# Routing scores taken from the residual sum, with mean-free sign vectors, and row placing and expert tiles issued four to six steps earlier

## The edit

The scores are made from `y`, the residual sum, and no longer from its normalised form `x1`. Normalising subtracts the row's mean and multiplies by a positive factor, so the largest score is kept if each sign vector has its own mean subtracted: two small matmuls of a matrix of ones with the signs (`sum_signs`, step 3) and one VectorE operation (`centre_signs`, step 5) make these vectors. The transposes of pair p go from step 9 after the pair's first step to 6, the copy on ScalarE from 10 (ahead of the exponents) to 6 (behind them), the scores from 11 to 7. Choosing, ranking, placing, the tables and the scatters move up by four steps, the expert tiles and their output by six. Tiles 0 and 1 use one PSUM bank for their transposes. The semaphores and the tile `x1T` get names to match; their declarations are left out below.

```diff
--- before.py
+++ after.py
@@ -65,7 +65,7 @@
 EXPERT_TILES = 39
 GROUP = 4
 CUT_GROUP = [max(g for g in range(len(GROUP_SIZES)) if GROUP_FIRST[g] < c) for c in CUTS]
-EARLY_SLOT = 72
+EARLY_SLOT = 66
 PACED = 12
 SLOTS = 150
 
@@ -162,6 +162,8 @@
         sigs = sb("sigs", [P, 2, X])
         sign_neg = sb("sign_neg", [P, 2, X])
         sign = sb("sign", [P, 2, X])
+        sign_half = sb("sign_half", [P, 2, X], F16)
+        centred = sb("centred", [P, 2, X])
         iota_i = sb("iota_i", [P, 2 * X], I32)
         iota_j = sb("iota_j", [P, MOST], I32)
         j_f = sb("j_f", [P, MOST])
@@ -194,7 +196,7 @@
         rstd = sb("rstd", [P, NT])
         nmr = sb("nmr", [P, NT])
         x1 = sb("x1", [P, NT, ROW])
-        x1T = sb("x1T", [P, 2, 2, 2, P])
+        yT = sb("yT", [P, 2, 2, 2, P])
 
 
         best = sb("best", [P, GROUP_MOST])
@@ -247,7 +249,7 @@
         proj_ps = [bank[i][:, :].rearrange("p (k e) -> p k e", k=2) for i in range(2)]
         eT_ps = bank[2][:, 0:E].rearrange("p (c t) -> p c t", c=2)
         ctx_pair = pair_banks[:, :, 0:2 * KVW].rearrange("p t (h e) -> p t h e", h=2)
-        x1T_ps = bank[5][:, :].rearrange("p (t c n) -> p t c n", t=2, c=2)
+        yT_ps = bank[5][:, :].rearrange("p (t c n) -> p t c n", t=2, c=2)
         score_ps = bank[6][:, 0:GROUP_MOST * X].rearrange("p (t e) -> p t e", t=GROUP_MOST)
         rank_ps = bank[6][:, GROUP_MOST * X:2 * GROUP_MOST * X].rearrange("p (t e) -> p t e", t=GROUP_MOST)
         count_ps = bank[6][:, 2 * GROUP_MOST * X:2 * GROUP_MOST * X + X]
@@ -260,7 +262,9 @@
             return n % 2 if n < PHASE_FIRST[-1] else (0, 1, 3)[n % 3]
 
         def xsT_bank(n):
-            return (2, 7)[n % 2] if n < PHASE_FIRST[-1] else (2, 7, 4)[n % 3]
+            if n < PHASE_FIRST[-1]:
+                return 2 if n < 2 else (2, 7)[n % 2]
+            return (2, 7, 4)[n % 3]
 
         def last_in_bank(bank_of, n):
 
@@ -358,7 +363,7 @@
 
         def scatter_slot(t):
             g = max(g for g in range(len(GROUP_SIZES)) if GROUP_FIRST[g] <= t)
-            return group_slot(g) + 15 + t - GROUP_FIRST[g]
+            return group_slot(g) + 11 + t - GROUP_FIRST[g]
 
         scatters = at(scatter_slot, NT)
 
@@ -545,11 +550,11 @@
                 act.wait_ge(lnv_ready, p + 1)
                 act.activation(rstd[:, pair_of(p)], lnv[:, pair_of(p)], ACT.Exp, scale=-0.5).then_inc(rstd_ready, 1)
 
-            def save_x1T(p):
-                act.wait_ge(x1T_ready, p + 1)
+            def save_yT(p):
+                act.wait_ge(yT_ready, p + 1)
                 if p >= 2:
                     act.wait_ge(scored, p - 1)
-                act.copy(x1T[:, p % 2], x1T_ps).then_inc(x1T_saved, 1)
+                act.copy(yT[:, p % 2], yT_ps).then_inc(yT_saved, 1)
 
             def save_gT(b):
                 act.wait_ge(g_done, BATCH * (b + 1))
@@ -607,8 +612,6 @@
                     scale_keys(t)
                 for t in fronts.get(S - 3, ()):
                     save_eT(t)
-                for p in pairs.get(S - 10, ()):
-                    save_x1T(p)
                 for b in kvs.get(S + 1, ()):
                     save_gT(b)
                 for p in pairs.get(S - 8, ()):
@@ -617,6 +620,8 @@
                 for t in fronts.get(S, ()):
                     key_exponents(t)
                     query_exponents(t)
+                for p in pairs.get(S - 6, ()):
+                    save_yT(p)
                 for n in tiles_c.get(S - 1, ()):
                     save_xsT(n)
                 for n in tiles_c.get(S - 5, ()):
@@ -651,7 +656,16 @@
                 dve.scalar_tensor_tensor(out=sign[:, :, :].rearrange("p c x -> p (c x)"),
                                          in0=sigs[:, :, :].rearrange("p c x -> p (c x)"), scalar=0.0,
                                          in1=sign_neg[:, :, :].rearrange("p c x -> p (c x)"), op0=ALU.is_gt,
-                                         op1=ALU.subtract).then_inc(sign_ready, 1)
+                                         op1=ALU.subtract).then_inc(sign_step, 1)
+                dve.wait_ge(sign_step, 2)
+                dve.tensor_copy(sign_half[:, :, :], sign[:, :, :]).then_inc(sign_whole, 1)
+
+            def centre_signs():
+
+                dve.wait_ge(sign_summed, 1)
+                dve.scalar_tensor_tensor(out=centred[:, :, :], in0=count_ps[:, None, :].to_broadcast([P, 2, X]),
+                                         scalar=-1.0 / E, in1=sign[:, :, :], op0=ALU.mult,
+                                         op1=ALU.add).then_inc(sign_ready, 1)
 
             def tables_start():
 
@@ -722,6 +736,7 @@
             def add_tokens(p):
                 dve.wait_ge(ctxn_ready, p + 1)
                 if 2 * p >= Y_RING:
+                    dve.wait_ge(yT_ready, p + 1 - Y_RING // 2)
                     dve.wait_ge(x1_ready, 2 * p + 2 - Y_RING)
                 dve.tensor_tensor(y[:, ring_pair(p, Y_RING), :], ctxn[:, p % 2], x_sb[:, ring_pair(p, X_RING), :],
                                   ALU.add).then_inc(y_ready, 1)
@@ -897,12 +912,12 @@
 
             routing, table, word = iter(()), iter(()), None
             for S in range(SLOTS):
-                for g in groups.get(S - 12, ()):
+                for g in groups.get(S - 8, ()):
                     routing = route(g)
-                for g in groups.get(S - 14, ()):
+                for g in groups.get(S - 10, ()):
                     routing = place(g)
-                if S - 16 in cut_at:
-                    table = tables(cut_at[S - 16])
+                if S - 12 in cut_at:
+                    table = tables(cut_at[S - 12])
 
                 for t in fronts.get(S - 1, ()):
                     key_scale(t)
@@ -940,7 +955,9 @@
                 if S == 1:
                     signs()
                     tables_start()
-                if S - 16 == group_slot(CUT_GROUP[-1]):
+                if S == 5:
+                    centre_signs()
+                if S - 12 == group_slot(CUT_GROUP[-1]):
                     for _ in table:
                         pass
 
@@ -1042,29 +1059,36 @@
                 last.then_inc(ctx_ready, 1)
 
             def token_transposes(p):
-                pe.wait_ge(x1_ready, 2 * p + 2)
+                pe.wait_ge(y_ready, p + 1)
                 if p:
-                    pe.wait_ge(x1T_saved, p)
+                    pe.wait_ge(yT_saved, p)
                 for t in range(2):
                     for c in range(2):
-                        last = pe.transpose(x1T_ps[:, t, c, :], x1[:, 2 * p + t, c * P:(c + 1) * P], ident[:, :])
-                last.then_inc(x1T_ready, 1)
+                        last = pe.transpose(yT_ps[:, t, c, :], y[:, (2 * p + t) % Y_RING, c * P:(c + 1) * P],
+                                            ident[:, :])
+                last.then_inc(yT_ready, 1)
 
             def scores(p):
                 g = max(g for g in range(len(GROUP_SIZES)) if GROUP_FIRST[g] <= 2 * p)
-                pe.wait_ge(x1T_saved, p + 1)
+                pe.wait_ge(yT_saved, p + 1)
                 if p == 0:
                     pe.wait_ge(sign_ready, 1)
                 if g:
                     pe.wait_ge(at_row_ready, g)
-                counted = len([k for k in range(len(CUTS)) if group_slot(CUT_GROUP[k]) + 15 < pair_slot(p) + 11])
+                counted = len([k for k in range(len(CUTS)) if group_slot(CUT_GROUP[k]) + 11 < pair_slot(p) + 7])
                 if counted:
                     pe.wait_ge(count_read, counted)
                 for t in range(2):
                     for c in range(2):
-                        last = pe.matmul(score_ps[:, 2 * p + t - GROUP_FIRST[g], :], x1T[:, p % 2, t, c, :],
-                                         sign[:, c, :], start=(c == 0), stop=(c == 1))
+                        last = pe.matmul(score_ps[:, 2 * p + t - GROUP_FIRST[g], :], yT[:, p % 2, t, c, :],
+                                         centred[:, c, :], start=(c == 0), stop=(c == 1))
                 last.then_inc(scored, 1)
+
+            def sum_signs():
+                pe.wait_ge(sign_whole, 1)
+                for c in range(2):
+                    last = pe.matmul(count_ps, ones[:, :], sign_half[:, c, :], start=(c == 0), stop=(c == 1))
+                last.then_inc(sign_summed, 1)
 
             def ranks(g):
 
@@ -1140,16 +1164,18 @@
                     query_transposes(t)
                 for t in ctxs.get(S, ()):
                     contexts(t)
-                for p in pairs.get(S - 9, ()):
+                for p in pairs.get(S - 6, ()):
                     token_transposes(p)
-                for p in pairs.get(S - 11, ()):
+                for p in pairs.get(S - 7, ()):
                     scores(p)
+                if S == 3:
+                    sum_signs()
                 for b in kvs.get(S, ()):
                     key_values(b)
-                for g in groups.get(S - 13, ()):
+                for g in groups.get(S - 9, ()):
                     ranks(g)
```

(9 more changed lines are left out.)

## The program it belongs to

```python
q = softmax((x @ Wq.T + bq) @ Wfq.T + bfq, axis=-1)
k = softmax((x @ Wk.T + bk) @ Wfk.T + bfk, axis=-1)
v = x @ Wv.T + bv
scores = einsum('bhsd,bhtd->bhst', q, k)            # per head
ctx = einsum('bhst,bhtd->bhsd', scores / scores.sum(-1), v)
x = layernorm(x + ctx)
idx = argmax(einsum('bsd,td->bst', x, sign(tile_sigs)), axis=-1)
x = layernorm(x + (x @ W[idx] + b[idx]))
```

## Where the time went without the edit

| | |
|---|---|
| median of 3 runs | 227.52 us (226.87 to 229.07) |
| the profiled execution's own time | 227.29 us |
| its span | 225.6 us |
| busy: PE / DVE / ACT / POOL | 187.6 / 154.2 / 125.2 / 102.2 us |
| chain that ended last | PE 59%, DVE 11%, issue 8%, DMA 6%, SPq 5%, POOL 4%, ACT 3% |
| mean granted TensorE clock | 0.926 of full speed |

### Its profile

The page is one execution under the profiler, slowest core; times in us unless marked ns, Lnnn a source line. Parts: engine busy times, 40 slices in busy tenths (PEclk is TensorE's granted clock), DMA queues, the critical chain, the costliest instruction groups (busy, mean ns, idle before and its releaser), DMA issues.

```text
span 225.6 us, 4528 instructions
## 1 busy us (share of the span) xinstructions
PE 187.6 (83%) x1068; PEld 157.1 (70%) x1068; DVE 154.2 (68%) x647; ACT 125.2 (56%) x353; POOL 102.2 (45%) x133
## 2 busy tenths in 40 slices
PE   6589999999998999999999589986986699993000
PEld 2467888888896888899898589775865478882000
DVE  0457666688889889789887885999885527776000
ACT  2016657457673775865786444455643447887200
POOL 6001331222354324765717143436677635777760
PEclk9999999999999999999999957999697969999555
DMA  4961449500630501613301172115666675732210
GB/s 123 353 224 48 142 129 349 174 0 3 247 128 3 186 0 46 242 55 97 135 1 51 54 199 84 51 49 168 180 195 249 190 214 147 220 122 74 87 42 0
DMA packets 21225, 28.56 MB, mean 127 GB/s; under 512 B 3117, under 2 KB 16942, under 8 KB 21072
## 3 DMA queue, kind: packets, MB, share of 16 engines
q1 hardware_dynamic: 17168, 19.34, 27.3%
q0 software_dynamic: 3456, 8.66, 10.5%
q10 hardware_dynamic: 576, 0.26, 0.6%
HBM read 18.52 MB, written 10.65 MB: 129 GB/s over the span
## 4 chain that ended last, share of the span: by engine, by line
PE 59%; DVE 11%; issue 8%; DMA 6%; SPq 5%; POOL 4%; ACT 3%; DVEq 1%; POOLq 1%; ACTq 0%
PE bank L990 20%; PE bank L1006 13%; PE pair_banks L1040 6%; POOL out L504 4%; PE bank L1117 4%; PE bank L1065 4%; DMA xT_sb<-in_xT 3%; PE bank L1030 3%; PE bank L1050 3%; PE pair_banks L1117 2%; PE bank L1017 2%; SPq L415 2%; DVE ctxn L717 2%; DMA xs<-routed_rows 1%; SPq L416 1%
## 5 line engine op out<-in xcount | busy, mean ns | idle before, releaser
L990 PE MATMUL bank<-wkq,xTs 128*128 128x512 f32 (+1 forms) x198 | 52.3, 400 | 2.5 <-DVE wkq L643 1.5
L504 POOL DMA_INDIRECT out<-o_sb,xs_id x39 | 37.9, 972 | 22.6 <-ACT o_sb L599 15.2
L495 POOL DMA_INDIRECT routed_rows<-x,row_of x32 | 32.6, 1020 | 20.7 <-DVE row_of L779 12.6
L488 POOL TENSOR_TENSOR esum<-esum,ekn 128x256 f32<-128x256 f32 x24 | 20.1, 837 | 48.2 <-ACT ekn L539 48.2
L1117 PE MATMUL bank<-w_sb,xsT 128*128 x128 | 37.2, 418 | 4.7 <-DVE yc L868 2.7
L990 PEld LDWEIGHTS bank<-wkq,xTs 128*128 128x128 f32 x198 | 34.1, 189 | 8.8 <-DVE wkq L643 1.9
L567 ACT ACTIVATE ek<-neg_s,neg_max 128x256 f32<-128x256 f32 x32 | 16.3, 509 | 41.5 <-DVE neg_max L679 41.5
L1006 PE MATMUL bank<-ekn,x_sb 128*128 128x256 f32 x128 | 32.6, 380 | 0.5 <-ACT ekn L539 0.3
L1117 PEld LDWEIGHTS bank<-w_sb,xsT 128*128 128x128 f32 x128 | 23.9, 208 | 8.9 <-issue 6.7
L1006 PEld LDWEIGHTS bank<-ekn,x_sb 128*128 128x128 f32 x128 | 23.8, 189 | 5.4 <-issue 1.2
L1040 PE MATMUL pair_banks<-kvd,eT_sb 128*128 128x136 f32 x128 | 21.6, 294 | 3.7 <-DVE ctxn L717 2.8
(11 more groups left out here) (124 smaller groups left out, 318.9 us busy)
## 6 DMA issues: line engine op xcount, KB each, us to landing
xs<-routed_rows SPq DMA_DIRECT2D x39, 132.0 KB, 2.3
xT_sb<-in_xT SPq DMA_DIRECT2D x8, 512.0 KB, 4.5
x_sb<-in_x SPq DMA_DIRECT2D x8, 512.0 KB, 5.0
w_sb<-in_W SPq DMA_DIRECT2D x2, 1024.0 KB, 9.1
routed_rows<-filler SPq DMA_DIRECT2D x8, 132.0 KB
bias_sb<-in_b SPq DMA_DIRECT2D x1, 1024.0 KB, 7.1
out<-o_sb,xs_id POOLq DMA_INDIRECT x39, 2.5
routed_rows<-x,row_of POOLq DMA_INDIRECT x32, 2.6
```

What stands on the lines that cost most here:

```text
L488: pool.tensor_tensor(esum[:, b % 2, :], first_in, ekn[:, t % E_RING, :], ALU.add).then_inc(esum_ready, 1)
L495: pool.indirect_dma_start(out=rows, out_offset=bass.IndirectOffsetOnAxis(ap=row_of[:, t:t + 1], axis=0), in_=x1[:, t, :], in_offset=None, ...
L504: pool.indirect_dma_start(out=out, out_offset=bass.IndirectOffsetOnAxis(ap=xs_id[:, n:n + 1], axis=0), in_=o_sb[:, n % Y_RING, :], in_offs ...
L990: last = pe.matmul(proj_ps[t % 2][:, part, :], xTs[:, t % XT_RING, xi, c, :], wkq[:, wi, c, part, :], start=(xi + wi + c == 0), stop=((xi, ...
```

## Measured

Slower: a run takes 3.8% more time than it did.

The changed kernel took 237.17 us (236.32 to 240.02), the kernel before on the same chip 228.30 us: ratio 1.038, 95% interval 1.029 to 1.047.

What follows compares the result with a forecast made beforehand. TensorE, gapless until about 122 us, then a chain of routing, row placing and loading to the last expert phase with GpSimd's output writes, was taken to set the end. 227.5 - 3.9 + 0.6 = 224.2 us; range 220.0 to 227.6.

Steps and rivals of the forecast that it cites:

- The front stage: Up to the last projection: TensorE waits for the copy behind the query exponents, up to 2.3 us, 0.6 us counted.
- The 0.26 us for each pair: Scoring before the last projection: TensorE's predicted wait for the transposed copy, about 0.26 us for each of nine pairs.
- The late stage: From the last residual sum on: placing follows sooner, about 4.4 us less; 3.9 us kept as steps hold more expert work.
- The forecast's way to the slower side: First expert tile's rows not loaded, TensorE held: 2.5 us, plus 2.3 and 0.5 us elsewhere; 228.9 us; slower over 1%: 0.14.
- costs next to nothing: Sign sums for the new scores: claimed to cost next to nothing, with no term in the sum.

## Looking back

### Why the prediction was wrong

The forecast was 224.2 us, 4.1 us less than the 228.3 us measured beside it; the changed kernel took 237.2 us. The main cause of the outcome is the new place of the scoring in the engines' programs. TensorE, almost gapless before, now comes to the scores ahead of ScalarE's copy of the transposed tiles, which stands behind two exponents: it waits for that copy 4.6 us in 8 waits, where it waited 0.2 us before, and loses more behind these waits. With nothing changed but the copy put ahead of the exponents the ratio to the kernel before fell from 1.038 to 1.005 (0.997 to 1.014), by the medians from 1.039 to 1.015. With the new arithmetic at the old places nothing was lost. A second, smaller part is a wait for the residual sum, told below.

The spans of the two profiled executions differ by 9.9 us. They come together as follows, each from starts in the two timelines: 2.0 us more up to the third projection, 10.2 us from there to the last one, 2.7 us from the last projection to the last residual sum; less 3.2 us from that sum to the padding table, less 1.8 us from the table to the end.

- **The front stage, "up to 2.3 us; I count a quarter, 0.6 us".** This is the step that failed: the term for TensorE's waits in the stage up to the last projection. The mechanism was named rightly: the copy stands behind the exponents, and the scores come too soon for it. The size was wrong: against the 0.6 us, the waits for the copy alone measured 4.6 us, and projections 2 to 31 took 10.2 us longer. The 0.26 us for each pair was near the truth in six of the eight waits (0.28 to 0.41 us). But it was taken from a step that holds key products ahead of the scores; where the step at a batch's end has none, TensorE comes to the scores earlier and waits 1.28 and 1.35 us. For counting only a quarter the prediction gave no reason, and TensorE did not catch up: outside projections 16 to 20 the waits for the copy sum to 3.3 us, and with the copy ahead of the exponents that part of the stage took 5.0 us less.
- **What the prediction didn't see: the residual sum.** The transposes now stand one step behind VectorE's addition of the residual; before, they stood four steps behind it and read the normalised tile. Around 67 us GpSimd adds the identity matrix to the expert weights (the product then contains the second residual), and meanwhile VectorE was held: a cast of 0.28 us took 2.32 us. The residual sum came late, TensorE waited 1.7 us for it and 1.3 us for the copy behind it, and its granted clock fell to a mean of 0.83 and 0.75 in the next 8 us. Projections 16 to 20 took 21.1 us and not 17.1. With GpSimd's addition left out and the copy ahead of the exponents they took 16.0 us, at full clock throughout. The addition alone isn't the cause: left out by itself it changed the ratio from 1.038 to 1.036, and the kernel before without it is the same as with it (0.997, 0.991 to 1.003).
- **About 1.4 us of the 10.2 us is no loss** but scoring done earlier: with the copy ahead and the addition left out, projections 2 to 31 took 98.87 us, against 97.44 us of the kernel before without the addition. Of the rest, 4.8 us went with the copy's order (109.02 to 104.21), and 3.9 us is what the addition then cost beyond its price in the kernel before (5.3 less 1.4). These are differences of single executions.
- **The late stage, "I keep 3.9 us of the 4.4".** The forecast took 4.4 us off because rows are placed four steps sooner behind the last residual sum, and gave 0.5 us back. From the last residual sum to the padding table 3.2 us were won, three quarters of the 4.4. But from the last projection to that sum it took 38.4 us and not 35.6: 2.7 us given back. From the last projection to the end the whole gain is 2.2 us (107.4 to 105.2). The prediction expected more expert work in these steps to slow them; that isn't shown to be the reason, for with the expert tiles put back to their old steps the same stretch took 39.6 us, at a lower clock (0.81 to 0.87, and 1.00 in the changed kernel).
- **The expert tiles moved up** help: put back alone they made it 243.3 us. The forecast's way to the slower side had the first of them hold TensorE while its rows load; the trace shows 0.4 us of such a wait on the weight loads from 120 to 190 us. It did not happen. For the front stage that way counted 2.3 us, against the 10.2 us measured.
- **The new arithmetic "costs next to nothing"** held: with all steps as before it took 230.2 us beside 229.2 us.
- **The first 2.0 us are not the change's.** The program up to the third projection is the same but for two tiny matmuls; that projection started between 18.8 and 22.0 us in the kernels run here. In the changed kernel the first weight products began 0.74 us later than before, behind a load, and took 3.78 us instead of 1.99 us; why they did is open.

Open is why the changed kernel with the copy ahead of the exponents spreads from 228.5 to 235.6 us. Only one of its executions, of 233.2 us, has a trace; it shows the held VectorE and the lower clock. The traces show that little decides which engine is held: GpSimd's addition starts when a load lands, in that execution 0.03 us ahead of VectorE's subtraction, and VectorE was held; with the scores one step later it began within 0.02 us of the residual sum, and GpSimd's addition was the one that took longer. Whether the executions of one kernel differ by this is not shown.

### What to carry to other kernels

Where one engine runs almost without gaps, price every move of its work by the distance to the last producer in program order, on each engine of the chain: here one place in ScalarE's order was worth 5.0 us of the front stage, and one more step between copy and scores 2.8 us, both counted outside projections 16 to 20. Don't count a fraction of a wait on such an engine without a reason: here the waits cost more than their own length, and more again where the clock fell behind them. A latency shortened at the end of a kernel is to be set against the steps ahead of it: 3.2 us were won and 2.7 us given back.

### What the runs showed of the hardware

A VectorE operation can be held until a GpSimd operation that began ahead of it ends. In the changed kernel a cast of 0.28 us took 2.32 us beside GpSimd's addition of the identity to the expert weights, 2.38 us (timeline):

```profile
66.76 2.38 POOL L478 TENSOR_TENSOR w_sb<-w_sb,ident 128x1024 f32<-128x1024 f32 x1 [1.53 <-DMA bias_sb<-in_b]
...
66.98 2.32 DVE L684 CAST xTs<-xT_sb 128x256 fp32r<-128x256 f32 x1
...
69.33 0.42 DVE L686 TENSOR_TENSOR xTs<-xT_sb,xTs 128x256 fp32r<-128x256 f32 x1
...
70.41 0.66 PE L1067 MATMUL bank<-ident,y 128*128 128x128 f32 x4 [1.71 <-DVE y L741]
```

In the kernel before the same addition ran from 64.55 us for 2.37 us; VectorE's operations that read PSUM kept their usual time of 0.42 us beside it, and the cast that followed at 65.86 us ended at 67.06 us, 0.14 us behind the addition. Beside the second addition, from 68.08 us, two operations of 128x8 took 1.84 us, elsewhere 0.36 us:

```profile
64.68 0.42 DVE L679 CUSTOM_DVE_ANT_0 neg_s<-bank,bk_row 128x256 f32<-128x256 f32 x1
...
65.86 1.20 DVE L670 CAST xTs<-xT_sb 128x256 fp32r<-128x256 f32 x1
...
68.77 1.84 DVE L703 TENSOR_SCALAR kvd<-head_mask,ksum 128x8 f32<-128x8 f32 x2
```

```profile
65.91 2.95 POOL L478 TENSOR_TENSOR w_sb<-w_sb,ident 128x1024 f32<-128x1024 f32 x1 [1.28 <-DMA bias_sb<-in_b]
65.93 0.68 DVE L741 TENSOR_TENSOR y<-ctxn,x_sb 128x512 f32<-128x512 f32 x1
```

TensorE's granted clock fell after a short shortage: in the changed kernel with the copy ahead of the exponents, 2.70 us busy of 64 to 68 us and 3.43 us of the next four were followed by a mean clock of 0.50, that is its lower level, from 72 to 76 us:

```profile
64.00:68.00 4.00, 2.70 (x15) 1.96 (x13) 3.64 (x8) 2.14 (x6) 2.37 (x1) 1.00 0.47 178
68.00:72.00 4.00, 3.43 (x23) 3.24 (x24) 3.05 (x13) 2.70 (x9) 0.29 (x1) 0.85 0.02 4
72.00:76.00 4.00, 4.00 (x15) 3.52 (x14) 2.33 (x8) 0.82 (x2) 2.76 (x2) 0.50 0.00 0
```

It doesn't fall each time: in the kernel before, 3.13 us busy of 68 to 72 us were followed by 1.00.
